# Routing rows to experts: pads written behind each expert's last row, normalisation and shared-expert tables in another order

## What was changed

The table in DRAM is no longer filled. Each expert's region is longer by one tile of 256 rows, and as soon as the ends of the experts' rows are known, SyncE writes 256 pad rows behind each expert's last row, from a tile of its own; one more write makes the dummy tile. The second normalisation, the transposes, the gate products and the first sigmoid stand in another order; VectorE takes the statistics of a batch in two halves. GpSimd makes the path mask of the last batch (three operations instead of VectorE's two), and the copies of second rows of batches 2 and 3 are VectorE's, behind the placing. The steps that compute the tables of tiles and experts stand between the steps of the shared expert, and VectorE does every third of its casts to 16 bits. TensorE begins the shared expert when the first banks are free, not all four.

```diff
-CAPACITY = B * S
+CAPACITY = B * S + ET
-FILL_ROWS = 13
+POOL_PATH = B - 1
+EARLY_COPIES = 2
...
+        def cast_by_dve(n):
+            return n >= 3 and n % 3 == 0
...
+            def pad(first):
+                rows = sorted_dram.ap()[first, :].rearrange("(p n) d -> p n d", n=PARTS)
+                sp.dma_start(rows, padding[:]).then_inc(pads_out, 16)
+
+            sp.wait_ge(ffn_const_ready, 1)
+            pad(slice(PAD_ROW, PAD_ROW + ET))
+            sp.wait_ge(ends_ready, 1)
+            for e in range(E):
+                pad(bass.ds(sp.value_load(end_row[0:1, e:e + 1], min_val=0, max_val=PAD_ROW - ET), ET))
+
             sp.wait_ge(table_ready, 2)
+            sp.wait_ge(pads_out, 16 * (E + 1))
             sp.wait_ge(scattered, 16 * TOP * TILES)
...
-            for b in range(B - 1):
+            for b in range(EARLY_COPIES):
                 second_copy(b)
-            pool.wait_ge(zeroed, 16)
+            pool.wait_ge(second_rows, 1 + EARLY_COPIES)
             for i, (t0, t1) in enumerate(ROUTED):
-                if i:
-                    second_copy(B - 1)
                 for k, src in enumerate((row_and_place, row_and_place2)):
                     pool.wait_ge(slots_ready, TOP * i + k + 1)
-                    if k:
-                        pool.wait_ge(second_rows, 1 + (t1 // TPB if i else B - 1))
                     for t in range(t0, t1):
+                        if k and t >= EARLY_COPIES * TPB and t % TPB == 0:
+                            pool.wait_ge(late_second_rows, t // TPB - EARLY_COPIES + 1)
...
-                if n == 2:
-                    act.wait_ge(ffn_const_ready, 1)
-                    act.dma_start(pads, padding.unsqueeze(1).to_broadcast([P, each // FILL_ROWS, FILL_ROWS * (H + 2)])
-                                  ).then_inc(zeroed, 16)
...
             normalise(0)
             deviation(1)
-            normalise(1)
             turned_high(0)
             deviation(2)
+            squash(0)
+            normalise(1)
             deviation(3)
-            squash(0)
+            turned_high(1)
             normalise(2)
-            turned_high(1)
             normalise(3)
             turned_high(2)
             turned_high(3)
             squash(1)
-            act.wait_ge(zeroed, 16)
...
             turn_batch(0)
+            ask_gate(0)
             turn_batch(1)
-            ask_gate(0)
+            count_rows(0)
             turn_batch(2)
-            count_rows(0)
+            ask_gate(1)
             turn_batch(3)
-            for g in range(1, B):
-                ask_gate(g)
-            count_rows(1)
-            pe.wait_ge(x2_ready, B)
+            ask_gate(2)
+            ask_gate(3)
...
-            sum_stats(0)
-            hold(3)
+            first_stats(0)
+            rest_stats(0)
+            first_stats(1)
             spread(0)
-            trace(3)
-            sum_stats(1)
+            rest_stats(1)
+            first_stats(2)
             spread(1)
-            sum_stats(2)
-            sum_stats(3)
+            rest_stats(2)
             turned_low(0)
             spread(2)
-            spread(3)
+            first_stats(3)
             keep_logits(0).then_inc(logits_ready, 1)
+            rest_stats(3)
             choose(0)
             place_rows(0)
+            spread(3)
             for g in range(1, B):
                 turned_low(g)
-            for g in range(1, B):
                 ins = keep_logits(g)
             ins.then_inc(logits_ready, 1)
             choose(1)
             place_rows(1)
+            dve.tensor_copy(end_row[:], first_row[0:1, len(ROUTED)]).then_inc(ends_ready, 1)
+            for b in range(EARLY_COPIES, B):
+                keep_second_row(b)
...
+            def shared_half(n):
+                b, c = n // NCH, n % NCH
+                if cast_by_dve(n):
+                    dve.wait_ge(s_gelu_done, n + 1)
+                    dve.tensor_copy(shared_hi[b][:, c, :], shared_g[:, n % 2, :]).then_inc(s_hi_by_dve, 1)
+                    dve.wait_ge(s_hi_by_dve, n // 3)
+                else:
+                    dve.wait_ge(s_hi_ready, casts_by_act(n))
+                dve.tensor_tensor(shared_lo[b][:, c, :], shared_g[:, n % 2, :], shared_hi[b][:, c, :], ALU.subtract
+                                  ).then_inc(s_hid_ready, 1)
...
-            routed(dve.tensor_reduce(tiles_of[:], exceeds[:], AX_X, ALU.add))
+            routed(dve.tensor_reduce(tiles_of[:], exceeds[:], AX_X, ALU.add), lambda: shared_half(4))
```

More of the change, by code:

```diff
@@ L133, in build @@
         x2 = sb("x2", [P, TILES, H])
-        padding = x2[:].rearrange("p n d -> p (n d)")[:, 0:FILL_ROWS * (H + 2)]
+        padding = sb("padding", [P, PARTS, H + 2])
         def piece(n):
@@ L201, in build @@
         unused = sb("unused", [P, E])
+        end_row = sb("end_row", [1, E], U32)
         skipped = sb("skipped", [1, EXPERT_TILES, E])
@@ L346, in build @@
         slots_ready = sem("slots_ready")
+        ends_ready = sem("ends_ready")
         table_ready = sem("table_ready")
-        zeroed = sem("zeroed")
+        pads_out = sem("pads_out")
         scattered = sem("scattered")
         second_rows = sem("second_rows")
+        late_second_rows = sem("late_second_rows")
+        pool_held = sem("pool_held")
+        path_by_pool = sem("path_by_pool")
         place_kept = sem("place_kept")
@@ L365, in build @@
         s_hi_ready = sem("s_hi_ready")
+        s_hi_by_dve = sem("s_hi_by_dve")
         s_hid_ready = sem("s_hid_ready")
@@ L439, in read_results, with casts_by_act @@
                                  ).then_inc(by_token_in[b], 16)
+        def cast_by_dve(n):
+            return n >= 3 and n % 3 == 0
+        def casts_by_act(n):
+            return sum(not cast_by_dve(k) for k in range(n + 1))
         def summed(n):
@@ L580, in _ @@
             pool.memset(same_token[:], 1.0)
-            pool.memset(padding, 0.0)
+            pool.memset(padding[:], 0.0)
             pool.memset(not_earlier[:], 0.0)
@@ L599, in _ @@
             pool.memset(same_token[:, :, 0], 0.0)
-            pool.memset(padding.rearrange("p (r d) -> p r d", d=H + 2)[:, :, H], float(TOP * B * S))
+            pool.memset(padding[:, :, H], float(TOP * B * S))
             pool.affine_select(out=not_earlier[:], in_=not_earlier[:], compare_op=ALU.is_ge, fill=-1.0, base=-1,
@@ L622, in _ @@
             walk(pool, 1, meet).then_inc(walked_by_pool, 1)
-            pool.wait_ge(met_ready, 1)
+            pool.wait_ge(bounds_ready, 1)
+            pool.tensor_scalar(held[:, POOL_PATH], columns[0:SMALL], bounds[:, 0, POOL_PATH:POOL_PATH + 1],
+                               bounds[:, 1, POOL_PATH:POOL_PATH + 1], ALU.max, ALU.min).then_inc(pool_held, 1)
+            pool.wait_ge(pool_held, 1)
+            pool.tensor_tensor(held[:, POOL_PATH], held[:, POOL_PATH], columns[0:SMALL], ALU.subtract).then_inc(pool_held, 1)
+            pool.wait_ge(pool_held, 2)
+            pool.tensor_scalar(on_path[:, POOL_PATH], held[:, POOL_PATH], 0.0, None, ALU.is_equal).then_inc(path_by_pool, 1)
             pool.iota(row_and_place2[:, :, H], pattern=[[P, TILES]], base=B * S, channel_multiplier=1,
@@ L627, in second_copy @@
             def second_copy(b):
-                pool.wait_ge(y2_ready, b + 1)
+                pool.wait_ge(y2_ready, TPB * (b + 1))
                 pool.tensor_copy(row_and_place2[:, batch_tiles(b), 0:H], y[:, batch_tiles(b), :]
                                  ).then_inc(second_rows, 1)
-            for b in range(B - 1):
+            for b in range(EARLY_COPIES):
                 second_copy(b)
-            pool.wait_ge(zeroed, 16)
+            pool.wait_ge(second_rows, 1 + EARLY_COPIES)
             for i, (t0, t1) in enumerate(ROUTED):
-                if i:
-                    second_copy(B - 1)
                 for k, src in enumerate((row_and_place, row_and_place2)):
                     pool.wait_ge(slots_ready, TOP * i + k + 1)
-                    if k:
-                        pool.wait_ge(second_rows, 1 + (t1 // TPB if i else B - 1))
                     for t in range(t0, t1):
+                        if k and t >= EARLY_COPIES * TPB and t % TPB == 0:
+                            pool.wait_ge(late_second_rows, t // TPB - EARLY_COPIES + 1)
                         pool.indirect_dma_start(
@@ L701, in _ @@
             act.activation(gate_hi[:], gate_ld[:], ACT.Copy).then_inc(small_hi, 1)
-            each = (PAD_ROW + ET) // P
-            pads = sorted_dram.ap().rearrange("(p j r) d -> p j (r d)", j=each // FILL_ROWS, r=FILL_ROWS)
             for n in range(2 * (E + 1) + 1):
-                if n == 2:
-                    act.wait_ge(ffn_const_ready, 1)
-                    act.dma_start(pads, padding.unsqueeze(1).to_broadcast([P, each // FILL_ROWS, FILL_ROWS * (H + 2)])
-                                  ).then_inc(zeroed, 16)
                 if n < 2 * (E + 1):
@@ L759, in normalise @@
                 for t in group_list(g):
```

(84 more changed lines are left out.)

## What the kernel has to compute

```python
x = x + _L0_xattn_ref(ctx_1024, _layernorm(x, axis=-1))      # a dynamic-programming alignment (DTW)
xn = _layernorm(x, axis=-1)                                  # the second normalisation
scores = sigmoid(xn @ gate_w + bias)                         # 8 experts
top_scores, top_idx = top_k(scores, 2)
top_scores = top_scores / (sum(top_scores) + 1e-06)
hact = gelu(xn @ up_w[e] + up_b[e]); eo = hact @ down_w[e] + down_b[e]     # two experts per token
shared = (gelu(xn @ sw_up + sb_up) @ sw_down + sb_down) * 0.1
out = shared + combined                                      # weighted sum of eo * 0.1
out = out / (max(abs(out), axis=-1) + 1e-06); x = x + out
```

## Baseline

| what | value |
|---|---|
| runs before | 275.59, 278.08, 277.15 us (median 277.15) |
| profiled execution | 277.77 us, span 276.1 us |
| mean granted TensorE clock, share of full | 0.803 |
| busy: PE / DVE / ACT / POOL | 174.7 / 188.6 / 139.3 / 106.3 us |
| chain that ended last: DVE / POOL / issue / PE / DMA | 30 / 27 / 15 / 10 / 9% |
| of it the scatters into the table | 11% |
| of it the scatters of the experts' results | 14% |

### One profiled run, no edit

One profiled execution on the slowest core, in us unless ns is written; L12 is line 12 of the kernel. 1 busy time (PEld: TensorE's weight loads), 2 busy tenths in 40 slices (PEclk: granted clock), 3 DMA queues, 4 the chain that ended last, 5 costly groups with the idle time before them and its releaser, 6 DMA issues.

```text
span 276.1 us, 5316 instructions
## 1 busy us (share of the span) xinstructions
PE 174.7 (63%) x1281; PEld 114.2 (41%) x1282; DVE 188.6 (68%) x931; ACT 139.3 (50%) x349; POOL 106.3 (38%) x203
## 2 busy tenths in 40 slices
PE   1592059360993001484377896089999999998691
PEld 0240024020331001382221332058999999996440
DVE  2843899999991671698895557038888888872044
ACT  5532039230570303239648981047888888881033
POOL 8400040000000002301577777315888888877000
PEclk9999559955599555555567999669999999999977
DMA  7002989999345000000011111123233323200545
GB/s 196 15 1 91 111 265 361 420 418 407 90 91 91 8 1 1 1 2 1 30 48 46 53 48 57 45 65 81 80 94 91 90 84 90 86 8 3 170 134 152
DMA packets 35522, 28.49 MB, mean 103 GB/s; under 512 B 15059, under 2 KB 31281, under 8 KB 35493
## 3 DMA queue, kind: packets, MB, share of 16 engines
q1 hardware_dynamic: 29190, 13.93, 20.9%
q10 hardware_dynamic: 3807, 9.98, 9.2%
q0 software_dynamic: 2496, 4.24, 4.7%
HBM read 12.57 MB, written 16.48 MB: 105 GB/s over the span
## 4 chain that ended last, share of the span: by engine, by line
DVE 30%; POOL 27%; issue 15%; PE 10%; DMA 9%; ACT 3%; DVEq 1%; ACTq 1%; SPq 1%; POOLq 0%
POOL expert_dram L664 14%; POOL sorted_dram L643 11%; DVE arena_b L1137 7%; DVE edge L1128 4%; DVE arena_f L1132 3%; PE bank L1074 3%; DVE arena_c L1129 3%; DVE arena_f L1139 2%; PE bank L880 2%; DMA arena_c<-expert_dram 2%; PE bank L882 2%; DVE stats L1083 1%; PE bank L916 1%; DMA choice_dram<-arena_f 1%; POOL result_weight L650 1%
## 5 line engine op out<-in xcount | busy, mean ns | idle before, releaser
L664 POOL DMA_INDIRECT expert_dram<-arena_d,result_place x46 | 47.7, 1036 | 13.9 <-issue 12.2
L825 ACT ACTIVATE arena_f<-bank,tile_bias 128x256 f32<-128x256 f32 x92 | 36.2, 476 | 2.1 <-PE bank L983 1.5
L981 PE MATMUL bank<-down_hi,arena_d 128*128 x184 | 33.1, 220 | 1.5 <-DVE arena_g L1399 1.5
L982 PE MATMUL bank<-arena_a,up_hi 128*128 128x256 f16 (+1 forms) x108 | 33.1, 307 | 0.0
L1399 DVE TENSOR_TENSOR arena_g<-arena_f,arena_d 128x512 f16<-128x512 f32 x46 | 31.9, 694 | 1.6
L983 PE MATMUL bank<-down_hi,arena_g 128*128 x184 | 32.8, 219 | 0.0
L982 PE MATMUL bank<-down_lo,arena_d 128*128 x184 | 32.8, 219 | 0.0
L618 POOL COPY met_at<-arena_b 32x3 f16 (+1 forms) x26 | 3.9, 182 | 68.9 <-DVE arena_b L1197 64.7
L1137 DVE TENSOR_TENSOR_SCAN arena_b<-arena_c,edge,arena_a 64x33 f32<-64x33 f32 x92 | 25.6, 278 | 4.6 <-DMA arena_a<-dist_dram 4.6
L1397 DVE CAST arena_d<-arena_f 128x512 f16<-128x512 f32 x46 | 19.6, 427 | 9.1 <-ACT arena_f L825 7.7
L981 PE MATMUL bank<-arena_d,up_hi 128*128 128x256 f16 x92 | 25.6, 279 | 0.1
(11 more groups left out here) (241 smaller groups left out, 460.4 us busy)
## 6 DMA issues: line engine op xcount, KB each, us to landing
sorted_dram<-x ACTq DMA_DIRECT2D x1, 8450.0 KB, 30.3
arena_g<-sorted_dram SPq DMA_DIRECT2D x23, 130.0 KB
arena_d<-in_L_ffn_up_w SPq DMA_DIRECT2D x6, 256.0 KB, 4.9
arena_d<-in_L_ffn_down_w SPq DMA_DIRECT2D x5, 256.0 KB, 5.0
x_sb<-in_x SPq DMA_DIRECT2D x4, 256.0 KB, 4.5
arena_b<-expert_dram SPq DMA_DIRECT2D x4, 256.0 KB, 5.0
arena_c<-expert_dram ACTq DMA_DIRECT2D x4, 256.0 KB, 6.1
out<-x_sb SPq DMA_DIRECT2D x4, 256.0 KB, 2.3
```

Of the source, the lines that this page charges most:

```text
L664: pool.indirect_dma_start(out=expert_dram.ap(), in_=y_row[:, j % Y_SLOTS, n, :], in_offset=None, out_offset=bass.IndirectOffsetOnAxis(ap=p ...
L825: last = act.activation(hid[:, k, m, cols], banks[UP_BANK + HALVES * k + m][:, cols], ACT.Gelu, bias=bias, scale=1.0 / WSCALE)
L981: pe.matmul(o, a_hi, b_hi, start=start, stop=False)
L982: pe.matmul(o, a_hi, b_lo, start=False, stop=False)
```

## A guess before measuring

Bound taken: GpSimd issuing 32 indirect scatters at 1.27 us pitch, 133.41 to 174.68 us. First scatter 1.0 us earlier plus series 0.6 us shorter: 277.15 - 1.6 = 275.5 us, range 273.3 to 277.6.

## Measured

Change in run time: +0.59%.

The changed kernel takes 277.49 us (median of 42 runs, 274.6 to 279.35), the kernel before 276.23 us (42 runs beside them). The ratio is 1.0059, 95% interval 1.0039 to 1.0079: slower, clear of noise, by about 1.6 us (0.0059 x 276.23). The profiled execution took 278.71 us, its span is 277.0 us. The forecast was 275.5 us.

The account below looks back on a forecast made before the run.

Parts of the forecast that it names:

- The removed fill was worth nothing: DMA transfer of 8,450 KB, 30.3 us, between about 36 and 66 us: hidden beneath VectorE's recurrence, its removal given nothing.
- First sigmoid 1.3 us sooner, 0.3 us given back on VectorE: Second normalisation: table load begins about 1.3 us earlier; batch 3's statistics between first logits and first choice return some 0.3 us.
- a first scatter 1.0 us earlier: Ahead of GpSimd's scatters: first sigmoid and table load before the second batch's normalisation start the first scatter about 1.0 us earlier.
- the feared stall: Second group's slots move from 140.54 to about 142 us, where GpSimd ends the first eight scatters: stall of 0 to 1 us.
- The series of scatters 0.6 us shorter: GpSimd's 32 scatters: without the fourth copy of second rows, a pitch of 1.27 us instead of 1.85 us, gaining 0.6 us.
- the prediction's other side: VectorE's added copies and casts slow each scatter from 1.27 to 1.45 us, second group 2 us late: 279.5 us; no own chance.
- Pad writes on SyncE's queue: Nine writes beneath the scatters cost nothing; the last should land long before 174 us.
- the unchanged tail: After the last scatter: the expert loop and the tail were claimed to stay unchanged.

## Afterwards

### Why the prediction was wrong

It forecast 275.5 us, 1.6 us faster than its 277.15 us, with 0.10 for slower by over 1%. The kernel became 0.6% slower. The time of 277.49 us lies just inside its range of 273.3 to 277.6 us, the direction was wrong.

The time lies in the range because errors of similar size offset each other, which is luck: a cost that the prediction put at nothing (the gap below) and a gain that it put at nothing (the fill).

**The main cause: GpSimd's first scatter waited for code.** The step that failed: the prediction counted only what the slots wait for and let the first scatter follow them at the old distance. The slots did come sooner, released at 130.57 us instead of 132.49 us. But the scatter followed 3.08 us later instead of 0.92 us, a loss of 2.16 us, more than the whole gain of 1.92 us; this is why the kernel became slower and not faster. In between, an 8 KB instruction transfer ran at 131.6 us; before, it ran at 134.66 us, behind the start of the first scatter. The change had moved that scatter from GpSimd's instruction 195 to 197, behind a separate wait for the slots. With two one-element memsets put ahead of the scatter in the kernel before, the gap became 3.23 us, with the transfer inside it, and the kernel 0.75% slower (ratio 1.0075, 1.0041 to 1.0109). In both, the transfer starts 1.0 us after the slots release the wait. With eight put ahead of it in the changed kernel, no transfer lay in the gap, the gap was 0.92 us, and the ratio to the kernel before was 0.9955 (0.9907 to 1.0002) instead of 1.0059 (1.0039 to 1.0079). The Trainium skill, page "Runtime: NRT & Kernel Launch", section "Instruction fetch mechanics", has the next block fetched while the current one executes and the cost of a boundary "mostly hidden"; here it was not hidden and cost about 2.2 us. The likely reason is that the last instruction of the loaded code was the wait. The Trainium skill, page "Advanced Engine Details and Errata", section "Sequencer Loop", has engine instructions pushed into a queue, where they wait for their semaphores, and control instructions executed by the sequencer itself. The traces fit this if the separate wait is of the second kind: with the pads alone in the kernel before, where the wait for the slots is attached to the scatter, the scatter came 0.26 us after the slots. That a separate wait holds up the fetch is inferred from these gaps and not isolated by a run.

**The removed fill was worth nothing: wrong by 2 us or more, the other way.** The evidence for nothing was that VectorE's scans ran at the same rate beside the fill. They did, but the fill held SyncE's queue: a weight load there took 10.11 us to issue instead of 1.19 us, and a write of the choices that the recurrence produces left at 82.68 us instead of 79.96 us. The walk behind the recurrence began 1.77 us later, about 1.4 us of it for this reason. The pads alone in the kernel before gave 273.59 us beside 277.37 us, ratio 0.984 (0.978 to 0.990), with the last scatter 2.83 us sooner in the trace, 0.66 us of that because the wait for the slots was no longer separate there. So the rest of the change costs more than 0.6%: its ratio is 1.0059 / 0.984 = 1.022, an estimate from two series of which one has 4 runs; in the traces the last scatter of the changed kernel comes 3.99 us behind that of the pads alone.

**The mask on GpSimd: not in the sum at all.** GpSimd's two operations of 2.21 and 1.15 us on 77x512 elements stood beside VectorE's three compares, two of which took 0.80 and 1.33 us instead of 0.42 us. First statistics after the bounds came 1.32 us later than in the kernel before. With the mask on VectorE again the compares took 0.42 us and the first slots came 0.8 us sooner, but the last scatter did not (175.99 and 175.84 us), as one scatter grew to 2.93 us; so a cost of the mask in the kernel's time is not shown. The Trainium skill, page "SBUF — State Buffer", section "Who interferes with whom", has a VectorE instruction with two SBUF inputs contend with a GpSimd instruction that reads SBUF; the trace agrees for two of the three compares (0.42 us alone, 0.80 and 1.33 us beside it), while the middle one kept its 0.42 us.

**First sigmoid 1.3 us sooner, 0.3 us given back on VectorE: right in itself, eaten by the mask.** From first statistics to first sigmoid it took 6.72 us instead of 8.38 us, 1.66 us less, and from there to the slots 0.21 us more, at the cost of two more table loads. With the 1.32 us lost beside the mask, 0.13 us are left from the bounds to the slots; that the slots came 1.92 us sooner is owed to the 1.79 us gained ahead of the bounds, so the forecast of a first scatter 1.0 us earlier by this reordering did not come true. The second group's slots moved from 140.54 us to 141.27 us, and GpSimd did not wait for them. With the first scatter on time (the eight memsets) it went on 0.30 us behind its eighth scatter, as between any two; the feared stall did not come.

**The series of scatters 0.6 us shorter: the copy's part right, the sum wrong.** The fourth copy did leave the series. But the first to the last scatter took 42.19 us instead of 41.27 us, as the scatters' excess over 0.965 us rose from 1.33 us to 2.83 us in sum. That was the prediction's other side in kind, VectorE's copies and casts beside the scatters, at 1.5 us. (Its own sum for that side does not come out: 0.18 us more for each of 31 pitches is 5.6 us, and its 279.5 us has room for 4.) One scatter took 1.81 us beside VectorE's copies and the subtractions behind them. With the first scatter on time it took 2.64 us; with the copies moved to ScalarE as well it took 1.45 us, the series was 1.64 us shorter, and the ratio to the kernel before fell from 0.9955 to 0.9848, by more than the series explains. Copies are not the only cause: with the two memsets in the kernel before, one scatter took 1.69 us beside two subtractions alone. With tables and casts in the old order too, the series was 1.0 us shorter still but the time not better (0.9920), so that part is not shown to matter.

Pad writes on SyncE's queue (the last issued at 151.05 us, where the last scatter starts at 175.84 us) and the unchanged tail (101.42 us from last scatter to end before, 101.16 us after) came as forecast.

### What to carry to other kernels

Where an engine stands at a separate wait on the critical path, look at the instruction transfers of the DMA view: one that starts just behind the release, with the engine idle for "issue" until the work begins, is a cost that a few cheap instructions in idle time can move away, or bring about. A reordering is then measured together with where code boundaries happen to fall, so test it with a small shift before it is judged. And a transfer that leaves the busiest engine's rate untouched is not free: see what it does to the issue times of the queues beside it, and who waits at their end.

### What the runs showed of the hardware that was not expected

- An 8 KB transfer of instructions on queue 14 between the release of a wait and the next GpSimd instruction went with gaps of 3.08, 3.23 and 3.20 us in three kernels; without it they were 0.92 us in four others. In the three it started 1.0 to 1.1 us after the release.
- Beside the fill of 8,450 KB, issuing a 256 KB load took SyncE 10.11 us, and the two before and behind it 5.40 and 2.18 us, where the same three took 1.19, 1.14 and 0.44 us without the fill.
- GpSimd's issue of an indirect scatter, 0.96 us alone, took up to 2.93 us (in the run with the mask back) where VectorE ran two f32 copies and two 128x512 subtractions without a pause. The Trainium skill, page "SBUF — State Buffer", section "Who interferes with whom", names VectorE's copies as what starves GpSimd's descriptor writing; that agrees with 2.64 us becoming 1.45 us without the copies. But the scatters also stretched beside such subtractions alone, to 1.25 us in the kernel before (at 145.72 us) and to 1.69 us with two memsets put into it, and there the measurement decides.
